# Independent matmuls moved ahead of the maxima's rows and the last transposes at the end of each attention core

**Profile.** The page is one execution under the profiler, slowest core; times in us unless marked ns, Lnnn a source line. Parts: engine busy times, 40 slices in busy tenths (PEclk is TensorE's granted clock), DMA queues, the critical chain, the costliest instruction groups (busy, mean ns, idle before and its releaser), DMA issues.

```text
span 4433.7 us, 118621 instructions
## 1 busy us (share of the span) xinstructions
PE 4136.1 (93%) x37256; PEld 2885.0 (65%) x37256; DVE 2843.0 (64%) x8798; ACT 2590.6 (58%) x6081; POOL 2115.8 (48%) x2759
## 2 busy tenths in 40 slices
PE   6999999999999999999999999999999999999986
PEld 4666666666666666666666666666666666666653
DVE  3666666666666666666666666666666666666662
ACT  1465565666566556566566556556656666656653
POOL 3444554544544544544544445445445445545532
PEclk7999999999999999999999999999999999999997
DMA  3345445445445545544544544544554454454431
GB/s 95 79 75 84 78 71 85 80 67 85 82 66 84 82 69 82 77 76 79 78 78 76 79 79 75 78 82 75 76 83 75 74 84 78 71 84 79 69 51 26
DMA packets 384896, 337.45 MB, mean 76 GB/s; under 512 B 51792, under 2 KB 376528, under 8 KB 376528
## 3 DMA queue, kind: packets, MB, share of 16 engines
q1 hardware_dynamic: 384848, 336.83, 46.2%
HBM read 81.23 MB, written 19.37 MB: 23 GB/s over the span
## 4 chain that ended last, share of the span: by engine, by line
PE 76%; ACT 8%; DVE 6%; issue 6%; POOL 3%; ACTq 0%; SPq 0%; DVEq 0%; DMA 0%; POOLq 0%
PE sc_bank L914 12%; PE mx_bank L892 12%; PE work L1021 11%; PE av_bank L935 10%; PE work L979 7%; PE work L990 6%; PE work L946 5%; PE work L935 5%; PE work L966 3%; PE work L1001 2%; DVE maxes L650 2%; PE work L1122 2%; ACT xn L550 2%; ACT probs L508 2%; ACT attT L497 1%
## 5 line engine op out<-in xcount | busy, mean ns | idle before, releaser
L650 DVE TENSOR_REDUCE maxes<-mx_bank 128x2 f32<-128x394 f32 (+1 forms) x3072 | 1644.9, 560 | 785.2 <-PE mx_bank L892 763.1
L508 ACT ACTIVATE probs<-sc_bank 128x394 f32<-128x394 f32 (+1 forms) x3072 | 1437.2, 499 | 477.5 <-PE sc_bank L914 470.0
L914 PE MATMUL sc_bank<-stack_q,stack_k 99*128 99x197 bf16 (+1 forms) x6144 | 1035.7, 251 | 62.8 <-ACT probs L508 58.8
L892 PE MATMUL mx_bank<-stack_k,stack_q 96*128 96x197 bf16 (+1 forms) x6144 | 1018.5, 252 | 64.3 <-DVE maxes L650 54.2
L380 POOL TENSOR_TENSOR parts<-rest,ones 128x394 bf16<-128x394 f32 x384 | 324.0, 844 | 1079.4 <-DVE rest L693 1079.4
L892 PEld LDWEIGHTS mx_bank<-stack_k,stack_q 96*128 96x128 bf16 (+1 forms) x6144 | 542.2, 106 | 422.8 <-issue 201.8
L914 PEld LDWEIGHTS sc_bank<-stack_q,stack_k 99*128 99x128 bf16 (+1 forms) x6144 | 532.4, 106 | 313.2 <-ACT probs L508 252.7
L1021 PE MATMUL work<-const,xin 128*128 128x192 f32 (+1 forms) x3072 | 544.9, 327 | 0.8 <-DVE down_b L640 0.7
L935 PE MATMUL av_bank<-probs,val 128*32 128x197 f32 x8192 | 528.2, 341 | 0.0
L1021 PEld LDWEIGHTS work<-const,xin 128*128 128x128 f32 (+1 forms) x3072 | 456.7, 166 | 28.4 <-issue 1.3
L693 DVE SCALAR_TENSOR_TENSOR rest<-work,const,parts 128x394 f32<-128x394 f32 x384 | 231.7, 616 | 333.6 <-ACT parts L524 333.6
(11 more groups left out here) (123 smaller groups left out, 6170.0 us busy)
## 6 DMA issues: line engine op xcount, KB each, us to landing
xin<-x_dram SPq DMA_DIRECT2D x64, 1182.0 KB, 5.2
stack_q<-parts SPq DMA_DIRECT2D x768, 98.5 KB, 3.6
stack_k<-parts SPq DMA_DIRECT2D x768, 98.5 KB, 4.9
stack_q<-parts SPq DMA_DIRECT2D x768, 49.2 KB, 4.4
stack_k<-parts SPq DMA_DIRECT2D x768, 49.2 KB, 2.4
out_dram<-res SPq DMA_DIRECT2D x64, 192.0 KB
out_dram<-res SPq DMA_DIRECT2D x64, 103.5 KB
const<-const_dram SPq DMA_DIRECT2D x1, 3683.0 KB, 11.8
```

The costliest lines, as they stand in the source:

```text
L508: nc.scalar.activation(probs[0:ROWS[T], q % 2, T, 2 * hp:2 * hp + 2, :], sc_bank[step % 2][0:ROWS[T], 0:2 * S].rearrange("p (h s) -> p h s ...
L650: nc.vector.tensor_reduce(maxes[0:ROWS[T], 2 * b + T, h:h + 2], mx_bank[step % 2][0:ROWS[T], 0:2 * S].rearrange("p (h s) -> p h s", h=2), ...
L892: last = nc.tensor.matmul(mx_bank[step % 2][0:ROWS[T], h * S:(h + 1) * S], part(stack_q[s], KS, h0 + h, b, COLS[T]), part(stack_k[s], KS, ...
L914: last = nc.tensor.matmul(sc_bank[step % 2][0:ROWS[T], h * S:(h + 1) * S], part(stack_k[s], KM, h0 + h, b, COLS[T]), part(stack_q[s], KM, ...
```

**Starting point.**

| what | us |
|---|---|
| median of 3 runs | 4431.18 |
| profiled execution, its own time | 4435.49 |
| its span | 4433.7 |
| TensorE matmuls busy | 4136.1 (93%) |
| VectorE busy | 2843.0 (64%) |
| ScalarE busy | 2590.6 (58%) |
| GpSimd busy | 2115.8 (48%) |
| TensorE idle ahead of the transposes of attT (L946), ended by ScalarE's copy (L497) | 51.0 |
| share of TensorE in the chain that ended last | 76% |
| mean granted TensorE clock | 0.985 |

**Task.**

```python
tokens = concat(cls, patches @ W_map.T + b_map) + positions     # 768 -> 192
x   = (tokens - mean_image) / sqrt(var_image + eps) * ln_w + ln_b
h   = tokens + attention_1(x)             # per-head q, k, v of x
h   = h + attention_2(layernorm(h)) @ w_proj + b_proj
f   = relu(layernorm(h) @ W1.T + b1) @ W2.T + b2
out = h + layernorm(f @ Wo.T + bo) * gamma + beta
# attention: softmax(q k^T / 4) v, with the row maxima taken off
```

**Patch.** At the end of core 1, the first row tile (128 tokens) of the first image's embedding runs after the last products with the values and ahead of the maxima's rows and of the last heads' transposes. At the end of core 2, the values v1 of the first image do so. The transposes of heads 4 to 7 move into the core, behind step 22, and their normalisation on VectorE moves to behind the last maxima of the core, ahead of the split of the maxima. ScalarE copies the first image's values ahead of the maxima's rows, and the list of jobs follows (v1_0 ahead of mt1).

```diff
@@ -76,8 +76,8 @@
         ("mt2", "c2", 2), ("ot1_2", "c1", 0),
         ("emb_0", "e", 1), ("emb_1", "e", 2), ("xt2_0", "c1", 0), ("xt2_1", "c1", 1),
         ("g2_0", "c1", 2), ("g2_1", "c1", 0), ("g2_2", "c1", 1), ("mean", "e", 0), ("var", "e", 1),
-        ("ot2_0", "c2", 0), ("ot2_1", "c2", 1), ("mt1", "a", 2), ("ot2_2", "c2", 0),
-        ("v1_0", "a", 1), ("v1_1", "a", 2), ("xt1_0", "e", 0), ("xt1_1", "e", 1),
+        ("ot2_0", "c2", 0), ("ot2_1", "c2", 1), ("v1_0", "a", 1), ("mt1", "a", 2), ("ot2_2", "c2", 0),
+        ("v1_1", "a", 2), ("xt1_0", "e", 0), ("xt1_1", "e", 1),
         ("at_0", "c2", 2), ("at_1", "c2", 0), ("g1_0", "e", 1), ("proj_0", "c2", 2), ("proj_1", "c2", 0),
         ("g1_1", "e", 1), ("g1_2", "e", 2), ("v2_0", "c1", 0), ("v2_1", "c1", 1),
         ("ft_0", "c2", 2), ("ft_1", "c2", 0), ("up", "c2", 1)]
@@ -589,8 +589,9 @@
                 elif B.c1:
                     beside_2(2)
                 if B.a:
+                    values(B, 0, (0,))
                     max_rows(B, 0, i + 1)
-                    values(B, 0)
+                    values(B, 0, (1,))
                 if B.e:
                     evacuate(B, "xt1", xT[0])
                 if B.c2:
@@ -771,13 +772,14 @@
                         output_rows(B, step)
                     if B.c1 and step == 19:
                         normalise(B, 0, i, 0)
+                    if B.c1 and step == STEPS - 1:
+                        normalise(B, 0, i, 1)
                 if B.c2:
                     split_maxima(B.passes)
                 if B.c1:
                     if above(i):
                         dve.wait_ge(h1_kept, i)
                     dve.wait_ge(tok_kept, i + 1)
-                    normalise(B, 0, i, 1)
                     normalise(B, 0, i, 2)
                     k, count = B.job("ot1_2")
                     dve.wait_ge(read[k], count)
@@ -816,10 +818,11 @@
                         embedded_images(B, step)
                     if B.c2 and step == 19:
                         normalise(B, 1, i - 1, 0)
+                    if B.c2 and step == STEPS - 1:
+                        normalise(B, 1, i - 1, 1)
                 if B.a:
                     split_maxima(B.passes + int(B.c2))
                 if B.c2:
-                    normalise(B, 1, i - 1, 1)
                     normalise(B, 1, i - 1, 2)
                 if B.e:
                     rests(B, 0, i + 2, (0,))
@@ -992,9 +995,9 @@
                                                     start=half == 0, stop=half == len(xT_) - 1)
                     last.then_inc(full[k], 1)
 
-            def values_1(B):
-
-                for b in range(IMGS):
+            def values_1(B, images):
+
+                for b in images:
                     k, ps = begin(B, f"v1_{b}")
                     for T in range(2):
                         for half, (c0, c1) in enumerate(((0, P), (P, D))):
@@ -1010,12 +1013,14 @@
                                             start=T == 0, stop=T == 1)
                 last.then_inc(full[k], 1)
 
-            def embed(B, b, maxima):
-
-
-                if B.e:
-                    k, ps = begin(B, f"emb_{b}")
-                for T in range(2):
+            def embed(B, b, maxima, row_tiles=range(2)):
+
+
+                if B.e and 0 in row_tiles:
+                    begin(B, f"emb_{b}")
+                k, _ = B.job(f"emb_{b}")
+                ps = work[k]
+                for T in row_tiles:
                     for ch in range(CH):
                         if B.e:
                             last = nc.tensor.matmul(ps[0:ROWS[T], T * D:(T + 1) * D],
@@ -1023,21 +1028,23 @@
                                                     start=ch == 0, stop=ch == CH - 1)
                         if maxima is not None and (T, ch) in EMBED_MAXIMA:
                             for_maxima(maxima, EMBED_MAXIMA.index((T, ch)))
-                if B.e:
+                if B.e and 1 in row_tiles:
                     last.then_inc(full[k], 1)
 
-            def whole_core(B, s, scores, maxima, between):
+            def whole_core(B, s, scores, maxima, between, meanwhile):
 
                 def beside(step):
                     between(step)
                     if scores is not None and step == 16:
                         attention_rows(B, s, 0, scores[2])
+                    if scores is not None and step == STEPS - 2:
+                        attention_rows(B, s, 1, scores[2])
 
                 core(scores, maxima, beside)
                 if scores is not None:
-                    attention_rows(B, s, 1, scores[2])
                     times_values(scores, QUADS - 1, 0)
                     times_values(scores, QUADS - 1, 1)
+                meanwhile()
                 if maxima is not None:
                     max_columns(B, 1 - s, maxima[2])
                 if scores is not None:
@@ -1054,11 +1061,16 @@
                         pe.wait_ge(read[k], n)
                         rows_times(B, "down", [hid], [down_w[:]])
 
+                def first_rows():
+
+                    if B.e:
+                        pe.wait_ge(x_in, 16 * (i + 3))
+                        embed(B, 0, None, (0,))
+
                 whole_core(B, 0, (0, i, B.cores, B.lent(0)) if B.c1 else None,
-                           (1, i - 1, B.passes) if B.c2 else None, ffn_output)
+                           (1, i - 1, B.passes) if B.c2 else None, ffn_output, first_rows)
                 if B.e:
-                    pe.wait_ge(x_in, 16 * (i + 3))
-                    embed(B, 0, None)
+                    embed(B, 0, None, (1,))
                 if B.a:
                     embed(B, 1, maxima_2)
                 elif B.e:
@@ -1084,10 +1096,15 @@
                         pe.wait_ge(e_done, i + 3)
                         image_sum(B, "var", lambda T: e_img[0:ROWS[T], T, :])
 
+                def first_values():
+
+                    if B.a:
+                        values_1(B, (0,))
+
                 whole_core(B, 1, (1, i - 1, B.cores + int(B.c1), B.lent(1)) if B.c2 else None,
-                           maxima_2, work_2)
+                           maxima_2, work_2, first_values)
                 if B.a:
-                    values_1(B)
+                    values_1(B, (1,))
                 if B.e:
                     transposed(B, "xt1", xl, lambda n: pe.wait_ge(xl_done, IMGS * (i + 2) + n // 2 + 1))
                 if B.c2:
```

**Forecast.** TensorE was taken to bound the kernel, busy for 93% of the span. 4431 + 97 (core 1) - 26 (core 2) - 1 (two turns without an embedding) = 4501 us; predicted 4500 us, 8 times in 10 between 4470 and 4517.

**Effect.** Slower: a run takes 1.9% more time than it did.

| what | before | after |
|---|---|---|
| median, us | 4433.53 (4 runs) | 4517.66 (4 runs, 4516.92 to 4522.95) |
| ratio to before | 1 | 1.0191 (95% interval 1.0174 to 1.0209) |
| span of the profiled execution, us | 4433.7 | 4516.5 |
| TensorE matmuls busy, us | 4136.1 | 4153.2 |
| TensorE idle ahead of the transposes of attT, us | 51.0 | 1.2 |

The account below looks back on a forecast made before the run.

Parts of the forecast that it names:

- Main cause: End of core 1: last transposes start 1.56 us later behind the row tile; TensorE would wait about 2 us at maxima 2.
- the chain has no slack: Core 1, last transposes to maxima 2: this chain, not TensorE's own work, sets the time there.
- nothing that takes the gain back: End of core 2: the gap goes and what follows starts 0.40 us earlier, 64 x 0.40 = 26 us saved.
- a stretch longer by 1.56 us per turn: Core 1, up to maxima 2: the stretch grows by 1.56 us in 62 turns, 97 us.
- taken to cost and gain nothing: Transposes and normalisation of heads 4 to 7, moved into the core: displace equal work, no cost seen.
- The rival that the prediction named: Chain from the last transposes has hidden slack, both 0.40 us gaps go: 4380 us; faster by over 0.2% 0.08.

**Why the direction was right and the size was wrong.**

The prediction was 4500 us, between 4470 and 4517; 4517.66 was measured, 0.66 us above the range. The forecast change was +69 us, the measured one +84.

- **Main cause, predicted and shown.** At the end of attention core 1 the row tile of the embedding holds TensorE for 2.15 us while the last heads' transposes stand behind it. Those open the chain normalise, h1, statistics, GpSimd's shift, first embedding, VectorE's read of maxima 0, and TensorE needs that read before it can start maxima 2, the third of the next core's maxima. TensorE then idled 1.79 us in each turn; from its last embedding matmuls ahead of maxima 2 to maxima 2 it took 2.92 us (2022.96 to 2025.88) where it had taken 1.11 (2049.55 to 2050.66). With the row tile put back behind the transposes, and the rest of the change kept, the kernel took 4413.46 us, 104 less. With the row tile left in place but VectorE freed from its wait for the shift, it took 4436.13 us, 81.5 less. The claim that the chain has no slack held.
- **Core 2, where the prediction saw nothing that takes the gain back: this step failed.** The 0.40 us gained ahead of the last transposes of core 2 was counted as 64 x 0.40 = 26 us saved. The change at core 2's end alone gave 4435.14 us against 4433.38: nothing. The gap was filled, and the same time came back in small waits. The first image's values took 0.93 us instead of 0.74; their weight loads wait about 0.3 us for VectorE's read of their bank. The second image's values started 0.78 us behind the last transposes instead of 0.49; their weight loads wait about 0.4 us for ScalarE's copy of the maxima's rows out of their bank, a copy that the change puts behind the first image's values. That these two waits are what takes the gain back is read from the trace; no run separated them.
- **Core 1, a stretch longer by 1.56 us per turn: mis-sized, 1.15 measured.** The stretch runs from step 22, the step of scores before the last, to maxima 2, 12.10 us before and 13.25 after. The 1.56 us were a row tile of 1.96 us less the gap of 0.40. The row tile took 2.15 us, and the gap gave 0.47. Two gains were missing. The transposes of heads 4 to 7 inside the core were taken to cost and gain nothing, but the last products with the values were over 2.50 us behind the scores of step 22, before 2.90: the transposes filled a wait of 0.23 us ahead of the last maxima, and took 0.44 us to the next start instead of 0.59. And the chain itself got shorter by 0.13 us (8.44 to 8.31 us from the transposes to maxima 2). So 2.15 - 0.47 - 0.40 - 0.13 = 1.15 us.
- **Half clock: missed.** In 6 of 36 turns the granted clock fell to about half behind the longer wait, 1.26 us each, 13 us in all over the run. The prediction took a stall as lost time alone.

The first two errors have opposite signs and nearly cancel (26 us against 62 x 0.41 = 25), so that the sum came as near as it did is luck. The clock's 13 us is about what is left; without them the time would have been about 4505 us, inside the range.

The rival that the prediction named, that the chain has slack which absorbs the delayed start and the kernel falls to 4380 us, did not hold: with both gaps filled the time rose.

**What to carry to other kernels.**

A gap of an in-order engine ahead of an operation is not free room: what is put in it delays the operation by its length less the gap, here a row tile of 2.15 us against a gap of 0.40, and the question is what hangs on that operation. Follow it through the other engines until it comes back as a wait of the first one; here the operation that opens the long chain belonged first, and the filler behind it: the same change with the row tile left behind the transposes gained 0.5%. Work that is brought forward to fill a gap also brings forward its own wait for its bank: at core 2's end the gap was filled and the time stayed.

**What the runs showed of the hardware.**

- A stall of 1.79 us of TensorE, after work at full clock, was followed in 6 of 36 turns by about 3.8 us at a mean granted clock of 0.55, so nearly all of it at 1.2 GHz. With the row tile alone moved and a wait of 1.78 us, it was 11 of 35. The kernel before, the two with that wait gone and the one with core 2's part alone had no such turn in the middle of the run. The stretches ahead look alike in the turns with and without it (busy 2.21 of 4.00 us and 2.11 of 3.90). The turns that fell came regularly, every sixth or seventh in the first kernel and every third or fourth in the second; what sets this rhythm stays open. The Trainium skill, "TensorE: Matmul & The Clock Gate", section "What's actually happening", says that the gate sets the clock by how busy the array has lately been, and has two levels. The clock records of this trace show these two levels, and the falls in the middle of the run stand only in the kernels with the longer stall; that most stalls brought no fall is not explained here.
- VectorE's two additions of h1 took 0.66 and 0.57 us before, with GpSimd's product with gamma running beside them, and 0.56 and 0.54 us after, when that product had ended 0.56 us ahead of the first; together this is the 0.13 us by which the chain got shorter. GpSimd's product, two instructions, took 2.00 us beside the additions and 1.75 without. With the row tile put back behind the transposes the two ran beside each other again, and the product took 2.01 us, but the additions only 0.58 and 0.57: the first one overlapped the product's first instruction for 0.18 us, where it had been 0.24 before. The Trainium skill, "SBUF — State Buffer", section "SBUF: two separate sides", says that VectorE operations with two SBUF inputs contend with GpSimd for a port, and that the one that comes second is blocked. The trace fits this: in each of these overlaps the second one took longer by about the overlap less 0.15 us (0.10 for 0.24, 0.02 for 0.18, and 0.26 for the 0.40 by which the product's second instruction overlapped the addition). No run moved the product alone.
